# A state-space layer and a quantized feed-forward on 8 cores: sums and Wo contiguous in HBM, projection stores by SyncE, b1 in two parts, two pieces of w2 tile by tile

## The edit

The sums of the first layer lie in HBM as 8 rows of 128 x 8192 instead of blocks of 128 x 512, so that a quarter of a row is read in pieces of 8 KB instead of 2 KB. Wo is laid out by the host so that each load reads whole contiguous pieces of 16 KB for each partition, instead of 16 pieces of 1 KB. SyncE instead of ScalarE issues the stores of the projection, behind the four loads of a row. The first two quarters of b1 are loaded when the first layer's block 14 is done. Steps of the first row and the evictions of the projection are spread differently. The pieces of w2 that run tile by tile at the end are the last two instead of the last four.

```diff
-    Wo_hbm = dram("Wo", [D, D], F32)
+    Wo_hbm = dram("Wo", [8, 128, 16 * 256], F32)
-    S1_hbm = dram("S1sc", [8, 16, 128, 512], F32, "Internal")
+    S1_hbm = dram("S1sc", [8, 128, INNER], F32, "Internal")
-    ROW_DVE = [0] + [2 * c for c in range(1, 16)]
-    ROW_ACT = [0, 1, 3, 6, 8, 8, 10, 14, 18, 20, 22, 24, 24, 28, 32, 36]
+    ROW_DVE = [0, 1, 2, 4, 7, 10] + [2 * c for c in range(6, 16)]
+    ROW_ACT = [0, 1, 2, 3, 6, 8, 10, 14, 18, 20, 22, 24, 24, 28, 32, 36]
-    WO_GELU = {(3, 1): (5, 6), (3, 3): (7, 8), (4, 1): (14, 15), (4, 3): (16, 17), (5, 1): (23, 24), (5, 3): (25, 26)}
+    WO_GELU = {(3, 0): (5,), (3, 1): (6,), (3, 2): (7,), (3, 3): (8,), (4, 0): (14,), (4, 1): (15,), (4, 2): (16,),
+               (4, 3): (17,), (5, 0): (23,), (5, 1): (24,), (5, 2): (25,), (5, 3): (26,)}
+    def wo_stores(t):
+        return {2: range(0, 2), 3: range(2, 11), 4: range(11, 20), 5: range(20, 32)}.get(t, range(0))
     def f2_tile_end(db, t):
-        return 8 * (16 * db + 15) + t + 1 if db < 3 else 8 * 60 + 4 * (t + 1)
+        return 8 * (16 * db + 15) + t + 1 if db < 3 else 8 * 62 + 2 * (t + 1)
...
+            e.wait_ge(f1_done, BLOCK_END[14])
+            b1_load(0)
+            b1_load(1)
             e.wait_ge(f1_done, 128)
...
             for t in range(8):
                 for c in range(4):
-                    if t == 0:
-                        e.dma_start(out=b1B[:, c * 2048:(c + 1) * 2048],
-                                    in_=b1B_hbm[:, c * 2048:(c + 1) * 2048]).then_inc(row_in[c], 16)
-                    else:
+                    if t == 0 and c >= 2:
+                        b1_load(c)
+                    if t >= 1:
                         e.wait_ge(q2_done, 8 * (t - 1) + 2 * c + 2)
-                    e.dma_start(out=row[:, c * 2048:(c + 1) * 2048].rearrange("p (b i) -> p b i", b=4),
-                                in_=S1_hbm[t, 4 * c:4 * c + 4].rearrange("b p i -> p b i")).then_inc(row_in[c], 16)
+                    e.dma_start(out=row[:, c * 2048:(c + 1) * 2048],
+                                in_=S1_hbm[t][:, c * 2048:(c + 1) * 2048]).then_inc(row_in[c], 16)
+                for u in wo_stores(t):
+                    p, t2 = u // 4, 2 * (u % 4)
+                    e.wait_ge(sev_done, u + 1)
+                    e.dma_start(out=s_hbm[8 * (p // 2) + t2:8 * (p // 2) + t2 + 2, :, 256 * (p % 2):256 * (p % 2) + 256
+                                          ].rearrange("t p c -> p t c"),
+                                in_=sev[u % 3].rearrange("p (t c) -> p t c", t=2)).then_inc(s_out[u % 3], 16)
...
-                e.dma_start(out=S1_hbm[t, ib], in_=ev1[n % 4][:]).then_inc(s1_out[n % 4], 16)
+                e.dma_start(out=S1_hbm[t][:, ib * 512:(ib + 1) * 512], in_=ev1[n % 4][:]).then_inc(s1_out[n % 4], 16)
...
                 e.activation(out=sev[u % 3][:], in_=wo_bank(u), func=AF.Copy).then_inc(sev_done, 1)
-                e.wait_ge(sev_done, u + 1)
-
-                p, t = u // 4, 2 * (u % 4)
-                e.dma_start(out=s_hbm[8 * (p // 2) + t:8 * (p // 2) + t + 2, :, 256 * (p % 2):256 * (p % 2) + 256
-                                      ].rearrange("t p c -> p t c"),
-                            in_=sev[u % 3].rearrange("p (t c) -> p t c", t=2)).then_inc(s_out[u % 3], 16)
...
-            for q in range(60):
+            for q in range(62):
                 e.wait_ge(*signs_ready(q))
                 for t in range(8):
                     group2(q, t)
-            for q in range(60, 64):
+            for q in range(62, 64):
                 e.wait_ge(*signs_ready(q))
             for t in range(8):
-                for q in range(60, 64):
+                for q in range(62, 64):
                     group2(q, t)
...
-                e.dma_start(out=wo_place(p).rearrange("p (k c) -> p k c", k=16),
-                            in_=Wo_hbm[:, p * 256:(p + 1) * 256].rearrange("(k p) c -> p k c", p=128)
-                            ).then_inc(wo_in[p % 2], 16)
+                e.dma_start(out=wo_place(p)[:], in_=Wo_hbm[p]).then_inc(wo_in[p % 2], 16)
```

More of the change, by code:

```diff
@@ L369, in _, with b1_load @@
                 e.dma_start(out=w1f[i % 3][:], in_=w1_hbm[q]).then_inc(w1_in[i % 3], 16)
+            def b1_load(c):
+                e.dma_start(out=b1B[:, c * 2048:(c + 1) * 2048], in_=b1B_hbm[:, c * 2048:(c + 1) * 2048]).then_inc(row_in[c], 16)
+            e.wait_ge(f1_done, BLOCK_END[14])
+            b1_load(0)
+            b1_load(1)
             e.wait_ge(f1_done, 128)
@@ L1342, in host_inputs @@
     bg = np.asarray(full["L0_attn_bg"], np.float32)
-    Wo = np.ascontiguousarray(np.asarray(full["L0_attn_Wo"], np.float32))
+    Wo = np.ascontiguousarray(np.asarray(full["L0_attn_Wo"], np.float32).reshape(16, 128, 8, 256).transpose(2, 1, 0, 3)
+                              ).reshape(8, 128, 16 * 256)
     A = np.asarray(full["L0_attn_A"], np.float32)
```

## The program it belongs to

```python
# x (4, 2048, 2048); inner width 8192; 32 heads, state 128
xn = _layernorm(x)
s = recurrent(xn)     # scan; y_full = (y + xg * Dp) * sigmoid(xn @ Wg + bg); s = y_full @ Wo
def bit_linear(x, w, b, dim_in):
    x_norm = simple_rms_norm(x, dim_in)
    x_q = activation_quant(x_norm)              # one scale for each row of x
    w_q = jnp.sign(w) * jnp.mean(jnp.abs(w))
    return jnp.einsum('bsd,od->bso', x_q, w_q) + b
h = _gelu(bit_linear(xn, w1, b1, 2048))         # 8192 wide
x = x + s * _silu(bit_linear(h, w2, b2, 8192))
```

## Where the time went without the edit

| | us |
|---|---|
| median of 3 runs | 1529.72 |
| the profiled execution's own time | 1525.64 |
| its span (slowest core; the cores 1504.7 to 1524.1) | 1524.1 |
| TensorE busy | 1345.9 (88%) |
| VectorE busy | 997.5 (65%) |
| ScalarE busy | 854.8 (56%) |
| chain that ended last | TensorE 59%, issue 12%, DMA 11%, VectorE 8%, ScalarE 7% |
| TensorE busy, 686 to 729 (gate, first row) | 32.85 of 43 |
| TensorE busy, 729 to 824 (rest of the gate) | 92.41 of 95 |
| TensorE busy, 824 to 988 (Wo, rows 2 to 5) | 134.94 of 164 |
| TensorE busy, 988 to 1058 (rows 6 and 7) | 17.93 of 70, clock 0.50 |
| TensorE busy, 1058 to 1474 (second layer) | 415.98 of 416 |
| TensorE busy, 1474 to 1524 (end) | 30.25 of 50 |

### One profiled run, no edit

One profiled execution on the slowest core, in us unless ns is written; L12 is line 12 of the kernel. 1 busy time (PEld: TensorE's weight loads), 2 busy tenths in 40 slices (PEclk: granted clock), 3 DMA queues, 4 the chain that ended last, 5 costly groups with the idle time before them and its releaser, 6 DMA issues.

```text
span 1524.1 us, 20107 instructions; the slowest of 8 cores (1504.7 to 1524.1 us)
## 1 busy us (share of the span) xinstructions
PE 1345.9 (88%) x6978; PEld 649.4 (43%) x6978; DVE 997.5 (65%) x886; ACT 854.8 (56%) x746; POOL 69.6 (5%) x104
## 2 busy tenths in 40 slices
PE   2799998999999999998899986724999999999967
PEld 1344444443333333333445875612444444444433
DVE  6862457349999999963888774587544444432446
ACT  4652456249999989954577665888434334331111
POOL 1100001000000000001000001000001001000000
PEclk9999999999999999999899998855999999999989
DMA  9967658435566555549857598544868667649998
GB/s 299 328 226 196 224 201 273 135 111 192 196 206 202 198 189 189 189 111 259 146 130 170 174 228 186 156 143 154 311 214 274 248 224 294 229 164 193 282 258 275
DMA packets 110323, 319.21 MB, mean 209 GB/s; under 512 B 9600, under 2 KB 34176, under 8 KB 89040
## 3 DMA queue, kind: packets, MB, share of 16 engines
q1 hardware_dynamic: 55344, 222.32, 45.6%
q0 software_dynamic: 24640, 45.16, 14.0%
q10 hardware_dynamic: 30240, 50.46, 8.9%
HBM read 273.07 MB, written 62.92 MB: 220 GB/s over the span
## 4 chain that ended last, share of the span: by engine, by line
PE 59%; issue 12%; DMA 11%; DVE 8%; ACT 7%; ACTq 1%; SPq 1%; DVEq 0%; POOL 0%; POOLq 0%
PE pm L1190 29%; PE pm L1019 12%; PE pm L1103 5%; DVE d L820 4%; PE pm L1088 3%; PE pm L1169 3%; DMA row<-S1sc 3%; DMA WoB<-Wo 2%; PE pm L1066 2%; DMA w1f<-w1blk 2%; DMA S1sc<-ev 2%; PE pm L1127 1%; DVE d L828 1%; DVE ev L720 1%; PE pm L1078 1%
## 5 line engine op out<-in xcount | busy, mean ns | idle before, releaser
L1019 PE MATMUL pm<-sl,k1T 128*128 128x512 bf16 x2048 | 465.5, 384 | 19.3 <-ACT k1T L513 19.3
L1190 PE MATMUL pm<-sg,k2T 128*128 128x512 bf16 x2048 | 446.4, 381 | 14.0 <-DMA sg<-sgsc 12.6
L1019 PEld LDWEIGHTS pm<-sl,k1T 128*128 128x128 bf16 x2048 | 195.4, 99 | 286.6 <-issue 70.9
L1190 PEld LDWEIGHTS pm<-sg,k2T 128*128 128x128 bf16 x2048 | 201.1, 98 | 259.1 <-issue 20.4
L951 DVE TENSOR_REDUCE aw<-w2f 128x1 f32<-128x2048 f32 x64 | 145.7, 2284 | 141.4 <-DMA w2f<-w2blk 141.2
L688 ACT ACTIVATE sg<-w2f 128x2048 bf16<-128x2048 f32 x46 | 87.8, 1910 | 178.6 <-PE pm L1190 169.9
L1169 PE MATMUL pm<-WoB,yfB 128*128 128x256 bf16 x1024 | 118.7, 279 | 14.3 <-DMA WoB<-Wo 11.2
L460 ACT ACTIVATE sl<-w1f 128x2048 bf16<-128x2048 f32 x64 | 121.6, 1900 | 17.2 <-DMA w1f<-w1blk 9.4
L1103 PE MATMUL pm<-xnT_ow,WgB 128*128 128x512 bf16 x512 | 117.7, 388 | 1.2 <-DVE yfB L934 1.2
L1169 PEld LDWEIGHTS pm<-WoB,yfB 128*128 128x128 bf16 x1024 | 102.1, 100 | 29.3 <-issue 15.2
L713 DVE TENSOR_REDUCE aw<-w1f 128x1 f32<-128x2048 f32 x48 | 108.7, 2265 | 0.1
(11 more groups left out here) (111 smaller groups left out, 1265.2 us busy)
## 6 DMA issues: line engine op xcount, KB each, us to landing
w1f<-w1blk SPq DMA_DIRECT2D x80, 1024.0 KB, 5.5
w2f<-w2blk SPq DMA_DIRECT2D x64, 1024.0 KB, 6.7
S1sc<-ev ACTq DMA_DIRECT2D x128, 256.0 KB, 3.6
row<-S1sc SPq DMA_DIRECT2D x32, 1024.0 KB, 8.4
xt<-x_sh POOLq DMA_DIRECT2D x8, 1024.0 KB, 7.4
WgB<-Wg POOLq DMA_DIRECT2D x16, 512.0 KB, 7.0
WoB<-Wo POOLq DMA_DIRECT2D x8, 1024.0 KB, 17.8
ssc<-sev ACTq DMA_DIRECT2D x32, 256.0 KB, 3.8
```

The lines of the kernel that those rows point to most:

```text
L1019: m = e.matmul(bank(n % 4), k1T[:, k * TOWN + t * 128:k * TOWN + (t + 1) * 128], sl_of(ib)[:, k * 512:(k + 1) * 512], start=(k == 0), stop ...
L1190: m = e.matmul(bank(t), k2T[t][:, ic * 128:(ic + 1) * 128], sg2[q % 4][:, c * 512:(c + 1) * 512], start=(ic == 0), stop=(ic == 63))
```

## Measured

The edit hardly moved the run time (-0.44%).

Over 20 runs of each kernel the time fell from a median of 1530.86 us to 1525.33 us. The ratio is 0.9956 (95% interval 0.9941 to 0.9972), or about 7 us; 31 us were forecast. Two of the 20 runs of either kernel took 3 to 5% longer, those of the changed kernel with a lower granted clock on half of the cores, and the ratio leaves them out.

A forecast was written before the change was run, and what follows sets the result against it. The change was taken to act where TensorE waits for others, between gate projection and second layer, and at the end, paced by loads and stores. Terms 9 + 9 + 7 + 5 + 1 = 31 us gave 1499 us, range 1484 to 1512.

The forecast's parts named there:

- the wait for Wo: Behind the gate stage, TensorE waits 11.2 us for Wo; one contiguous read should take most of this away: 9 us.
- VectorE's waits for a row: Of the 20 us or so left outside the gate, contiguous row quarters may save a third: 7 us.
- ScalarE's evictions: Projection evictions wait 0.6 us each for the one ahead, whose store ScalarE issues; 19 us over 32, taken as 5 us.
- The gate: Gate stage: loading half of b1 before and spreading the first row's steps removes VectorE's and TensorE's waits, some 9 us.
- the warning: In the projection, a store now queues behind row loads and the third eviction after needs its buffer; gain taken as 5 us.
- The forecast's own case for ending slower: Stores behind row loads hold ScalarE twice in each of rows 3 to 5 for 8.5 us: 51 us, 1550 us; chance 0.03.
- The end: After the second layer, TensorE's 12.63 us wait for signs is hidden, but loads and stores pace the end: 1 us.

## Review

### Why the prediction was wrong: the direction right, a gain of 31 us against 7

**The main cause.** The step that failed is the price of the stretch from the first Wo matmul to the second layer. The forecast took 9 us for the wait for Wo, 7 for VectorE's waits for a row and 5 for ScalarE's evictions, 21 us in all; the stretch took 230.8 us before and 230.9 after (226.9 in a second run of the same code). The waits that the change took out of rows 2 to 5 came back as another wait on the same path: ScalarE, which evicts the projection between the GELUs of a row, now waits 23.2 us for stores to free its three buffers (mean of the cores; 1.2 us before). That this wait lies on the path is shown for row 4: with three more buffers for three of its evictions, the time from row 3's scale factors to row 4's fell from 46.7 to 40.0 us, and the other rows' times stayed within 1 us. The whole stretch then took 223.0 us, still 7.8 of the 21 us. The same wait in row 5, of about 10 us, was left in place, so what it is worth stays open.

**Where the late stores come from.** Partly from the layouts themselves. With the two layouts alone, the stores issued by ScalarE and placed as before, the slowest store of a core took 18.2 us to land instead of 9.6 (mean of the cores), and the wait for stores rose from 1.2 to 6.4 us. The same bytes now move in 82675 pieces (the profile calls them packets) instead of 110323, all of the difference in the loads of rows and of Wo; the stores kept their pieces of 1 KB. The rest comes from how the stores are used: SyncE issues them behind four row loads, and the first eviction of a row now asks for its buffer one GELU earlier. With ScalarE issuing again the wait was 9.8 us, with the evictions at their old places among the GELUs 15.7, with six stores moved ahead of row loads 11.3. None of these alone is the whole.

The Trainium skill has a mechanism that fits ("DMA: Bandwidth & Descriptors", section on queues, rings and completion order). It says that SyncE's and ScalarE's queues are rings on the same 16 DMA engines, that an engine takes turns between rings packet by packet (a packet there is a group of descriptors, and a descriptor one piece), and that descriptors of one ring are consumed in order. By the Trainium skill, and for packets of as many pieces on either ring, an estimate is that a store of 256 KB in pieces of 1 KB lets 2 MB of a row in pieces of 8 KB go by, where it let 0.5 MB in pieces of 2 KB; at the 180 GB/s or so that all transfers of a core moved from 820 to 960 us that is some 12 us against 3. The slowest landings, 18.2 us against 9.6, differ by about as much; no run here shows the turns.

**The gate: right, and oversized.** That the first row's waits for its load hold TensorE, and that loading half of b1 early and spreading the steps would free it, came true: TensorE's waits behind VectorE's `sf`, which stands behind these steps, went from 7.8 to 0.7 us (mean of the cores). The forecast of 9 us was read from the slowest core. There the gate stage went from 146.1 to 139.4 us, a gain of 6.6 before rounding; over all cores the gain was 4.4 us (143.5 to 139.1). Part of what went came back in the same stage: TensorE's waits for the first row's transposes, which now fall into it, rose from nothing to 3.3 us, and those for VectorE's `yfB` from 3.9 to 5.0. With the layouts alone the mean was 141.3 us.

**Wo and the row's quarters: the waits were right, their worth was not.** The step "take most of the wait for Wo away: 9 us, and a third of the row's: 7 us" failed. The Wo wait did go (7.8 to 0.1 us, mean), and with the layouts alone the row's wait fell by 6.9 us as forecast. But those 14.6 us bought 4.6 us, while 5.2 us of new waits for stores appeared. In the full change the row's wait was back at 20.4 us.

**Stores by SyncE: the waits that went were replaced by longer ones.** The forecast took 5 us for freeing ScalarE of its issues, and warned that a store could stand behind row loads and hold the third eviction after it. ScalarE's waits behind its own evictions did go: 11.6 us before (mean of the cores), where the forecast counted 19 from nine waits of 0.6 us, and none after. But the warning, which had only been used to trim the gain, was the larger term: ScalarE was held by stores some 10 us in each of rows 4 and 5. The forecast's own case for ending slower, such waits twice in each of rows 3 to 5 for 51 us, thus came true at some 20. Who issues is not what decides: with ScalarE issuing again its waits for stores were 9.8 us and those behind its own evictions 14.1, together as much as the 23.2 us with SyncE. The stretch took 231.9 us then, and the kernel 0.1% more than before the change instead of 0.4% less, so SyncE's issuing is no loss, and with the new places of the evictions a small gain.

**The new places of the evictions: no term.** The change also moved evictions so that one stands behind each GELU, and the forecast gave this neither a cost nor a gain. With ScalarE issuing, the stretch took 226.2 us at the old places and 231.9 at the new; with SyncE issuing it took 225.4 us at the old places, and 230.9 and 226.9 in two runs at the new. So the new places took back 1.5 to 5.7 us where the layouts had gained 4.6; two traces of the same code differ by 4 us, so the size is not shown closer than that.

**The end: right that it brings nothing, less so why.** TensorE's work on the second layer shrank from 455.8 to 445.8 us (first to last matmul, mean of the cores), and the kernel did not end sooner. The forecast said that loads and stores pace the end. After the change they do, on all eight cores; before it, the chain that ended last still ran through TensorE on five of them. Both limits lay close together. With the last four pieces put back, TensorE idled 11.53 us again (slowest core) and the kernel took 1517.7 us, no more than with the change (ratios 0.9932 and 0.9956 to the kernel before).

What stays of 31 us is the gate's 4.4 us and little else, which fits a measured 5.5 to 7 us. The layouts alone did no worse than the whole change, so its other parts gained nothing on balance.

### What to carry to other kernels

Before adding up waits that a change removes, look for the buffer rings of the same stretch, here three eviction buffers, and ask when each slot is free again once loads around them get larger or their stores change queue: a ring with no slack turns a faster load into a wait of the evicting engine. In this stretch, in which TensorE, VectorE and ScalarE wait in turn, removing 14.6 us of waits gave back 4.6 us; so take a wait's worth from the period of the loop, measured with that wait alone removed, and not from the wait. Size a gain on the mean of the cores, not on the slowest one's row. And give each part of a change a term, or measure it by itself: here the two layouts alone did no worse than the whole change.

### What the hardware showed that was not expected

With contiguous loads other transfers landed later. When the rows' loads went from pieces of 2 KB to 8 KB and Wo's from 1 KB to 16 KB, the slowest store of 256 KB went from 9.6 to 18.2 us to land, with the stores themselves unchanged; a store still takes 2.1 us at the least. Which of the two layouts does it was not separated. Which engine's queue a store stood in made little difference to that: issued by ScalarE, the slowest store still took 20.2 us (mean of the cores), issued by SyncE 18.0.
